# A two-layer graph network on one core: waits for landings put between batches of eleven gathers

## The edit

`gather` gets the count at which its semaphore stands before the chunk. At every eleventh gather of a chunk (k = 11, 22, 33) GpSimd waits until all k gathers given out so far in this chunk have landed, adds one to a bookkeeping semaphore that no engine waits on, and goes on. Both layers' edge gathers use it; the gathers of 7 columns at the ends of the layers don't.

```diff
+    BATCH = 11
...
-            def gather(rows, table, index, width, landed):
+            def gather(rows, table, index, width, landed, before=None):
                 pool.sem_inc(gather_begun, 1)
                 for k in range(width):
+                    if before is not None and k > 0 and k % BATCH == 0:
+                        pool.wait_ge(landed, before + 16 * k)
+                        pool.sem_inc(gather_begun, 1)
                     pool.indirect_dma_start(out=rows[:, k, :], out_offset=None, in_=table,
                                             in_offset=bass.IndirectOffsetOnAxis(ap=index[:, k:k + 1], axis=0)
                                             ).then_inc(landed, 16)
...
-                    gather(rows0[:, h, :, :], table0, idx[:, h, :], layers[0].own, rows0_in[h])
+                    gather(rows0[:, h, :, :], table0, idx[:, h, :], layers[0].own, rows0_in[h],
+                           i * (16 * layers[0].own))
...
-                    gather(rows1[:, h, :, :], table1, idx[:, h, :], layers[1].own, rows1_in[h])
+                    gather(rows1[:, h, :, :], table1, idx[:, h, :], layers[1].own, rows1_in[h],
+                           i * (16 * layers[1].own))
```

## The computation

```python
# x (12500, 16); src, dst (412500,), sorted by dst; types: 90 kinds in layer 0, 8 kinds in layer 1
def layer0(h, he):
    h_src = h[src]
    e = concat([h_src @ Ws.T, he @ Ws.T, h[dst] @ Ws.T], axis=1) @ Wa.T
    msg = einsum('ei,eio->eo', h_src, W_rel[type_90]) * e
    return segment_sum(msg, dst, 12500)

def layer1(h):
    A = edge_emb[type_8].reshape(-1, 16, 16)
    m = segment_sum(einsum('emh,eh->em', A, h[src]), dst, 12500)
    ...                                   # a GRU cell of m and h
    return h_new

x = layernorm(x + layer0(x, edge_attr_16))
x = layernorm(x + layer1(x))
```

## Where the time went without the edit

| what | value |
|---|---|
| median of 3 runs | 6344.56 us |
| the profiled execution's own time | 6348.22 us |
| its span in the trace | 6345.4 us |
| GpSimd (POOL) busy | 4748.7 us, 75% |
| TensorE (PE) busy | 4994.0 us, 79% |
| ScalarE (ACT) busy | 4413.3 us, 70% |
| VectorE (DVE) busy | 4062.3 us, 64% |
| DMA, mean rate | 40 GB/s |
| layer 0's gathers, first and last start | 303.3 to 3266.7 us |
| layer 1's gathers, first and last start | 3430.8 to 6188.6 us |

### One profiled run, no edit

The page is one execution under the profiler, slowest core; times in us unless marked ns, Lnnn a source line. Parts: engine busy times, 40 slices in busy tenths (PEclk is TensorE's granted clock), DMA queues, the critical chain, the costliest instruction groups (busy, mean ns, idle before and its releaser), DMA issues.

```text
span 6345.4 us, 139324 instructions
## 1 busy us (share of the span) xinstructions
PE 4994.0 (79%) x53821; PEld 4712.4 (74%) x53821; DVE 4062.3 (64%) x8932; ACT 4413.3 (70%) x5373; POOL 4748.7 (75%) x4885
## 2 busy tenths in 40 slices
PE   4668777777777777877747898888889898989874
PEld 1367777777777777767746888888888888888873
DVE  5567666666666666666654766666666666666664
ACT  5667667676676767767635877787878787878763
POOL 5777777777777777777766777777777777777776
PEclk8689889898898888888866999999999999999995
DMA  9711111111111111111112222222222222222221
GB/s 303 265 27 37 30 37 37 37 31 33 37 37 35 30 37 37 37 34 31 37 44 45 18 18 18 18 18 18 18 18 18 18 18 18 18 18 18 18 17 14
DMA packets 650829, 252.53 MB, mean 40 GB/s; under 512 B 533184, under 2 KB 623673, under 8 KB 649654
## 3 DMA queue, kind: packets, MB, share of 16 engines
q0 software_dynamic: 156128, 44.51, 8.5%
q10 hardware_dynamic: 421870, 84.39, 7.8%
q1 hardware_dynamic: 72296, 115.06, 5.4%
HBM read 78.24 MB, written 164.99 MB: 38 GB/s over the span
## 4 chain that ended last, share of the span: by engine, by line
POOL 71%; issue 24%; DMA 3%; ACT 1%; PE 0%; DVE 0%; ACTq 0%; POOLq 0%; SPq 0%; DVEq 0%
POOL rows L516 68%; POOL sums L516 2%; DMA relation_table<-scanned 2%; DMA sums<-scanned,group_row 1%; ACT scanned L844 0%; POOL state L536 0%; ACTq L828 0%; PE ps_table L636 0%; DMA relation_table<-t_buf 0%; DMA scanned<-scanned 0%; DVE scanned L1155 0%; DMA scanned<-carry,fix_row 0%; POOL sums L536 0%; DMA rel_stack<-hot_key 0%; POOL cat L536 0%
## 5 line engine op out<-in xcount | busy, mean ns | idle before, releaser
L688 PE MATMUL ps_table<-node_parts,hot_key 128*128 128x192 bf16 (+1 forms) x44928 | 4155.4, 255 | 698.0 <-DVE by_in L1200 693.9
L688 PEld LDWEIGHTS ps_table<-node_parts,hot_key 128*128 128x128 bf16 x44928 | 3960.5, 101 | 779.2 <-DVE by_in L1200 669.9
L872 ACT ACTIVATE hot_key<-ps_misc,less_key 128x512 bf16<-128x512 f16 x3744 | 2216.7, 703 | 1578.8 <-PE ps_misc L664 1558.2
L516 POOL DMA_INDIRECT rows<-relation_table,idx x2288 | 2267.6, 991 | 697.1 <-issue 697.1
L516 POOL DMA_INDIRECT rows<-type_table,idx x2184 | 2093.7, 959 | 681.5 <-issue 665.0
L877 ACT ACTIVATE hot_key<-hot_key,ones 128x3072 bf16<-128x3072 bf16 (+1 forms) x468 | 1513.9, 3235 | 15.3
L1196 DVE TENSOR_REDUCE source<-picked 128x32 f32<-128x416 f32 x936 | 805.8, 861 | 32.2
L1191 DVE TENSOR_TENSOR picked<-ps_table,hot_tile 128x416 f32<-128x416 f32 x936 | 540.9, 578 | 442.8 <-PE ps_table L698 442.4
L1205 DVE TENSOR_REDUCE rows<-by_in 128x32 f32<-128x512 f32 (+1 forms) x988 | 694.1, 703 | 33.7
L1200 DVE TENSOR_TENSOR by_in<-ps_table,source 128x512 f32<-128x512 f32 (+1 forms) x936 | 660.5, 706 | 32.2
L1041 DVE SCALAR_TENSOR_TENSOR idx<-src_sb,t_sb 128x44 int32 (+3 forms) x108 | 22.1, 206 | 827.2 <-DMA rows<-relation_table,idx 567.3
(11 more groups left out here) (207 smaller groups left out, 1991.9 us busy)
## 6 DMA issues: line engine op xcount, KB each, us to landing
scanned<-scanned ACTq DMA_DIRECT2D x52, 992.0 KB, 4.5
relation_table<-scanned SPq DMA_DIRECT2D x50, 765.0 KB
relation_table<-t_buf SPq DMA_DIRECT2D x48, 765.0 KB
rows<-relation_table,idx POOLq DMA_INDIRECT x2288
rows<-type_table,idx POOLq DMA_INDIRECT x2184
scanned<-scanned ACTq DMA_DIRECT2D x52, 496.0 KB
he<-in_edge_attr SPq DMA_DIRECT2D x52, 434.0 KB
type_table<-t_buf SPq DMA_DIRECT2D x14, 448.0 KB, 3.0
```

Of the source, the lines that this page charges most:

```text
L516: pool.indirect_dma_start(out=rows[:, k, :], out_offset=None, in_=table, in_offset=bass.IndirectOffsetOnAxis(ap=index[:, k:k + 1], axis=0) ...
L688: pe.matmul(ps_table[duo][:, 0, t * BLOCK_W:t * BLOCK_W + width], hot_key[:, b, g, edges], node_parts[:, part, g:TILES:BLOCKS, :], start=( ...
L872: act.activation(hot_key[:, b, g, :], match_bank[:, 0, :], ACT.Abs, bias=less_key[:, g:g + 1])
```

## A guess before measuring

The prediction took GpSimd to bound the kernel, with no slack for a wait. 312 waits x 1.7 us = 530 us went to the end in full: 6345 + 530 = 6875 us, range 6750 to 7000 us.

## On the chip

Change in run time: +12.6%.

The kernel with the waits took 7150.00 us (median of 8 runs, 7139.35 to 7151.60) against 6347.16 us for the kernel before (8 runs), a ratio of 1.126 (95% interval 1.1246 to 1.1271): 803 us slower, where 530 were forecast, and outside the range that was given, 6750 to 7000 us. The spans of the two profiled executions, 6345.4 and 7130.1 us, lie 785 us apart.

The account below looks back on a forecast made before the run.

Parts of the forecast that it names:

- GpSimd sets the pace and nothing can take in a wait: At the edge gathers: GpSimd bounds the kernel, gathers follow at 0.94 + 0.30 us, so no slack takes in a wait.
- The count, three waits in each of 2 x 52 chunks: Waits at k = 11, 22 and 33 of each chunk in either layer: 2 x 52 x 3 = 312 waits.
- I take 2.0 us, so 1.7 us more than now: Gather's end to next start at each wait: 2.0 us, 1.7 us more than now; 312 x 1.7 = 530 us.
- two bounds: Price of a wait: VectorE started 1.7 us after a gather's end; GpSimd idled 2.32 us for its own DMA.
- Some landings are delayed by the chunk's stores: High-end case at the gathers' waits: the chunk's stores delay some landings; no size of its own.
- the high end: Every wait costs as where GpSimd waits for its own DMA, 630 us, and some landings are delayed by stores.
- The waits may save a part: Low end, edge gathers: fewer in flight shorten some gathers, saving part of 156 us over the usual 940 ns each.
- The way to a faster kernel, that the landing is mostly over by the time of the wait: At the gathers: waits drain the queue, are near free, 156 us come back, about 6190 us; faster by over 0.2%: 0.02.

## Review

### Why the prediction had the right cause and too small a sum

**The main cause of the measured 803 us** is that GpSimd, the engine with no slack, stood still 312 times for the landing of the gather it had just given out, 2.88 us each in the mean where 0.30 us lie between two gathers of an unbroken stream. With the same 312 waits at the same places, but each for all gathers except the last five, the kernel took 6341.95 us, the same as the kernel before beside it (ratio 1.0002, 0.9993 to 1.0012). So the waits as instructions cost nothing that could be measured, and the 803 us are the stand for the landing and the start behind it.

**GpSimd sets the pace and nothing can take in a wait: right.** The idle time before the edge gathers grew by 806 us, the gathers' busy time fell by 21 us, and the spans differ by 785 us, the same sum.

**The count, three waits in each of 2 x 52 chunks: right.** 312 waits are in the trace.

**"I take 2.0 us, so 1.7 us more than now", the price of one wait: too small, and this is the step that failed.** It stood for the time from the end of the awaited gather to the start of the next. The mean of that gap was (379.5 + 515.0) / 311 = 2.88 us, so 2.58 us more than the 0.30 us of an unbroken stream; 312 x 2.58 is 804 us, less the 21 us. Two parts make most of the difference:

- The usual gap is 2.2 us: 1.3 to 1.5 us from the gather's end to its landing, then 0.80 us for GpSimd to start again. The prediction had two bounds, 1.7 us for a landing as VectorE saw it and 2.32 us for the one place where GpSimd waited for its own DMA, and settled between them. The second, where the waiting engine was GpSimd itself, was the better measure. At 2.2 us the waits make 312 x 1.9 = 593 us, 63 us more than the 530 of the forecast.
- "Some landings are delayed by the chunk's stores" was put down as a possibility at the high end, without a price: 6345 + 630 us leave 25 us for it below the upper bound of 7000. It was nearly every chunk of layer 1: 50 of the 52 waits at k = 22 stood over 2.6 us, 5.36 us in the mean, because the store of 496 KB in 64-byte packets goes out some 2 us ahead of the awaited gather and keeps the DMA engines busy (91.7% of their time in the stretch looked at), so that the gather's own packets start late (5026.66 instead of some 5024.4 us in the chunk looked at). That is 52 x (5.36 - 2.2) = 164 us. With layer 1's waits at k = 11, 31 and 36 instead of 11, 22 and 33 the kernel took 6966.34 us, so 626 us more than the kernel before beside it instead of 803. With as many bytes stored in long packets, though other values, it took 6993.87 us, 653 us more, and the mean gap at k = 22 was 2.88 us; where the 0.7 us over a usual gap come from stays open. The other five places (layer 1's k = 11 and 33, and all three of layer 0) lie a little over 2.2 us too, some 50 us in all.

593 + 164 + 50 - 21 = 786 us, against 785 us between the spans. The four terms are read from the traces of the two kernels, so this sum shows where the time lies; the causes are shown by the runs.

The collision could have been forecast. The store of a chunk is given out when VectorE's scans of it are done, and VectorE starts them when the chunk's gathers have landed. So in layer 1 it falls at nearly the same place of the next chunk's gathers each time, from the 20th to the 23rd in 49 of 52 chunks in the trace of the kernel before, and the 22nd is the one that the wait at k = 22 needs. A wait at a fixed k meets a fixed phase, and the price is that of the phase, not an average over the chunk.

**"The waits may save a part" of the 156 us by which gathers are longer than their usual 940 ns, as fewer are in flight: 21 us.** The busy time fell by 5 us in layer 0 (mean 991 ns before, 989 after) and 16 us in layer 1. Whether long gathers come from many under way this doesn't settle, as there were few to begin with: a gather landed 2.3 to 2.4 us after its start in the usual case, and the next one starts after 1.25 us, so an estimate from these two is that about two are under way in an unbroken stream.

**The way to a faster kernel, that the landing is mostly over by the time of the wait: refuted.** At the usual wait 1.3 to 1.5 us of the landing were still to go. It is over only if the wait is for earlier gathers, and even then nothing is gained. With all but the last gather awaited the kernel still took 6653.83 us (ratio 1.0485, 1.0462 to 1.0509); with all but the last five, the old time.

The Trainium skill puts the fixed part of such a DMA at about 2.0 us, most of it the confirmation of the write and not the setup ("DMA: Bandwidth & Descriptors", section "Anatomy of one DMA — SWDGE (gpsimd) path"). The trace agrees roughly with the size: 2.28 and 2.43 us from a gather's start to its landing, to which the waiting engine adds its own start-up. On the shares it shows 0.94 us for the gather's instruction and 1.3 to 1.5 us behind it, with the first data packet 0.7 us after the instruction's end.

### What to carry to other kernels

Where one engine gives out DMAs back to back and bounds the kernel, a wait for the DMA it gave out last costs the rest of its round trip and a new start (here a gap of 2.2 us instead of 0.30, where the gathers follow one another at 1.25 us), while a wait for all but the last five was free here: if transfers in flight must be limited, let the wait lag, with a semaphore for each batch. Price each wait at its own phase of the loop, by what other queues have under way just then. For the price of restarting an engine, take a place in the trace where that same engine waits, not one where another engine does.

### What the runs showed of the hardware

- GpSimd needs 0.80 us from a landing that it waited for to the start of its next gather (0.02 + 0.02 + 0.76 us in the chain), and 0.30 us where the wait had been met before it came to it. It was the same in both layers, and where all gathers but the last were awaited.
- A store of 496 KB in 64-byte packets held up gathers of 128 rows that were given out behind it on another queue. In 50 of layer 1's 52 chunks the awaited gather started 0.3 to 2.9 us after the store, and its first data packet ran 3.1 to 4.1 us after its start, where 1.64 us is usual (worked out from the trace's packet records, packets and gathers paired by their order). Where it started 1.4 us or more after the store (32 chunks) it landed between 0.5 us before and 0.2 us after the store; where it started 0.3 to 0.7 us after it (18 chunks) it landed 1.4 to 2.9 us before the store, but still 4.7 to 6.3 us after its own start. The Trainium skill says that a DMA's completion write on an engine lands only after every earlier write of that engine, across its queues ("DMA: Bandwidth & Descriptors", section "Queues, rings and completion order"). Whether that rule added to the delay no run here shows, since the gather's data packets were late themselves.
- A store of 496 KB landed 8.0 us after the issue in 7936 packets of 64 bytes, and after 2.6 us in 128 long ones (medians).
